# Expert tiles in three tables behind the attention loop, with the last two groups gated between them

### What does this kernel compute?

```python
# second attention: x = x + softmax(mask(leaky_relu(h a1 + (h a2).T))) @ h,   h = layernorm(x)
# then x = x + moe(layernorm(x)):
logits = jnp.einsum('bsd,de->bse', x, gate_w) + gate_b
probs = jax.nn.softmax(logits, axis=-1)
top_probs, top_idx = jax.lax.top_k(probs, 2)
top_probs = top_probs / jnp.sum(top_probs, axis=-1, keepdims=True)
dispatch = jnp.sum(jax.nn.one_hot(top_idx, n_experts, dtype=x.dtype) * top_probs[..., None], axis=-2)
h1 = jnp.einsum('bsd,edh->bseh', x, w1)
h2 = jnp.einsum('bsd,edh->bseh', x, w2)
hidden = jax.nn.silu(h1) * h2
expert_out = jnp.einsum('bseh,eho->bseo', hidden, w3)
return jnp.einsum('bseo,bse->bso', expert_out, dispatch)
```

### Which lines change?

- The last stages become one block with the attention loop. Three tables take the place of one: table 0 (16 tiles, of full tiles from groups 0 to 3) is counted inside the loop, table 1 (16 tiles, groups 0 to 5) and table 2 (the other 47, all groups) between expert tiles. 79 tiles instead of 80.
- Finish, normalisation and gating of groups 6 and 7 are spread over steps 0 to 21 of the expert stage on DVE, ACT and PE; their 16 columns are scattered by GpSimd between the tiles.
- Input and output rings hold 24 tiles instead of 8; the turned input and the output of a tile share PSUM banks 0 and 1. DVE copies the turned inner rows of every tile, as before (`ACT_TURNS = 0`).
- Expert weights are loaded during the loop. All 16 loads of the final sum are issued at once into a buffer for all groups.
- The conditional path stands ahead of the loop, and what was saved for it (`x2_d`, `h_d`, `ab_d`) is gone.

```diff
-        with ExitStack() as c5:      # conditional path: stood behind the loop
+        with ExitStack() as c5:      # now ahead of it
...
-        TILES = K * N // P + NE
-        RING = 8
+        PHASE_AT = (0, 16, 32)
+        PHASE_FROM = (2 * SUP, 3 * SUP, NG)
+        TILES = K * N // P + NE - 1
+        PHASE_TILES = (16, 16, TILES - 32)
+        RING = 24
+        IN_SET, OUT_SET = 2, 4
...
+            def hidden_at(n):
+                return ps[:, 4 if n % 2 == 0 else 7, 0:HID]
+            def out_at(n):
+                return ps[:, (n + 1) % 2, P:2 * P]
+            LATE_TURN, LATE_TAKE, LATE_SCORE = (11, 12), (12, 13), (13, 14)
+            LATE_RANK, LATE_EXP = (16, 19), (17, 19)
...
+            @block.sync
+            def _(sp):
+                sp.wait_ge(m_ready, 2 * NB)
+                # w1, w2, w3 into w12 and w3_s
+                sp.wait_ge(m_ready, 3 * NB)
+                for t in range(TILES):
+                    if t in PHASE_AT:
+                        ph = PHASE_AT.index(t)
+                        sp.wait_ge(tables, ph + 1)
+                        for q in range(2):
+                            sp.wait_ge(near_s[f"scattered{q}"], PHASE_FROM[ph] // 2 * GK * 16)
+                    if t >= RING:
+                        sp.wait_ge(y_out[t % RING // OUT_SET], y_count(t))
+                    at_row = sp.value_load(row0[0:1, t:t + 1], min_val=0, max_val=SLOTS_E - P)
+                    sp.dma_start(xs[:, t % RING, :], xs_d[bass.ds(at_row, P), :]).then_inc(
+                        xs_in[t % RING // IN_SET], 16)
...
             @block.gpsimd
             def _(pool):
                 for n in range(EARLY):
                     gate_scatter(pool, near_s, n, n)
-                for q in range(2):
-                    pool.wait_ge(near_s[f"scattered{q}"], EARLY // 2 * GK * 16)
+                for t in range(TILES):
+                    if t == 16:
+                        gate_scatter(pool, near_s, EARLY, EARLY)
+                        gate_scatter(pool, near_s, EARLY + 1, EARLY + 1)
+                    pool.wait_ge(o_ready, t + 1)
+                    pool.indirect_dma_start(  # o_s of tile t to y_d
...
+                def turn_x(n):   # PE
+                    pe.wait_ge(xs_in[n % RING // IN_SET], ...)
+                    if n >= 2:
+                        pe.wait_ge(xsT_ready, n - 1)
+                        if n >= 5:
+                            pe.wait_ge(o_ready, n - 4)
+                    pe.transpose(ps[:, n % 2, 0:P], xs[:, n % RING, 0:D], ident[:, :]).then_inc(xsT_psum, 1)
...
+                def late(step):  # DVE, behind gate(step - 1) and take_hidden(step - 2)
+                    s, a, b = NSUP - 1, EARLY, EARLY + 1
+                    # steps 0-4 finish both groups; 5 measure; 6-8 gate_root; 9, 10 gate_rows
+                    # steps 11-13 count_table(1, 0..4); 14-17 gate_best, gate_index, gate_hot
+                    # steps 18-21 gate_allot and gate_weigh of a, then b; 21-24 count_table(2, 0..3)
...
+                        if 0 <= k - END_AT < 5:      # in the loop, k = 102 to 106
+                            count_table(0, k - END_AT)
```

More of the change, by code:

```diff
@@ L804, in gate_root @@
             if part == 0:
-                for b in range(g * GB, (g + 1) * GB):
+                for b in range(g * GB, (g + groups) * GB):
                     ch.add(dve.bn_aggr(mv[:, b, :], st6[:, b, :]))
@@ L842, in gate_score @@
             for b in range(GB):
-                last = pe.matmul(ps[:, 6 + n % 2, b * NE:(b + 1) * NE],
+                last = pe.matmul(ps[:, rank_bank(n), b * NE:(b + 1) * NE],
                                  yT[:, n % 2, b * P:(b + 1) * P], gw, start=True, stop=True)
@@ L1103, in _, with sem5, is_far @@
                 dve.wait_ge(bc_ready, 2 * SUP)
-        gates = ctx
+        BIG = 1e30
+        score = view(work, 4 * N, [N], F32, 4)
+        far_m = view(work, 8 * N, [N], BF16, 2)
+        pen = view(work, 8 * N, [N], F32, 4)
+        prob_T = pen
+        ident_bf = sb("ident_bf", [P, P], BF16)
+        with ExitStack() as c5:
+            def sem5(name):
+                return c5.enter_context(nc.semaphore(name))
+            far_b_psum = sem5("far_b_psum")
+            far_b_taken = sem5("far_b_taken")
+            far_mask = sem5("far_mask")
+            far_turned = sem5("far_turned")
+            far_max = sem5("far_max")
+            far_exp = sem5("far_exp")
+            far_pT_psum = sem5("far_pT_psum")
+            far_pT = sem5("far_pT")
+            far_sum = sem5("far_sum")
+            far_done = sem5("far_done")
+            far_chain = sem5("far_chain")
+            FC = 9
+            ps_all = ps[:, :, :].rearrange("p k c -> p (k c)")
+            block = c5.enter_context(nc.Block())
+            def is_far(eng):
+                return eng.value_load(far[0:1, 0:1], min_val=0, max_val=1)
+            @block.scalar
+            def _(act):
+                with act.If(is_far(act) > 0):
+                    with act.Fori(0, NG) as g:
+                        for b in range(GB):
+                            r = g * GB + b
+                            act.wait_ge(far_done, r + 1)
+                            m = mask_v[:, bass.ds(g, 1), :, b * P:(b + 1) * P].rearrange("p o j i -> p (o j) i")
+                            act.activation(far_m.rearrange("p (j i) -> p j i", j=NB), m, ACT.Relu).then_inc(
+                                far_mask, 1)
+                            act.wait_ge(far_max, r + 1)
+                            act.activation(score, score, ACT.Exp, bias=dn[:, 0, 0:1]).then_inc(far_exp, 1)
+                            act.wait_ge(far_pT_psum, r + 1)
+                            act.activation(prob_T, ps_all, ACT.Copy).then_inc(far_pT, 1)
+            @block.tensor
+            def _(pe):
+                with pe.If(is_far(pe) > 0):
+                    with pe.Fori(0, NB) as r:
+                        pe.wait_ge(far_done, r + 1)
+                        for j in range(NB):
+                            last = pe.matmul(ps_all[:, j * P:(j + 1) * P], ab[:, 1, j:j + 1].broadcast_to([P, P]),
+                                             ident[:, :], start=True, stop=True)
+                        last.then_inc(far_b_psum, 1)
+                        pe.wait_ge(far_b_taken, r + 1)
+                        pe.wait_ge(far_mask, r + 1)
+                        for j in range(NB):
+                            last = pe.matmul(ps_all[:, j * P:(j + 1) * P], far_m[:, j * P:(j + 1) * P],
+                                             ident_bf[:, :], start=True, stop=True)
+                        last.then_inc(far_turned, 1)
+                        pe.wait_ge(far_exp, r + 1)
+                        for j in range(NB):
+                            last = pe.transpose(ps_all[:, j * P:(j + 1) * P], score[:, j * P:(j + 1) * P], ident[:, :])
+                        last.then_inc(far_pT_psum, 1)
+                        pe.wait_ge(far_pT, r + 1)
+                        for j in range(NB):
+                            last = pe.matmul(ps[:, 0, 0:D], prob_T[:, j * P:(j + 1) * P], H[:, j, :],
+                                             start=(j == 0), stop=(j == NB - 1))
+                        last.then_inc(far_sum, 1)
+            @block.vector
+            def _(dve):
+                with dve.If(is_far(dve) > 0):
+                    dve.tensor_copy(ident_bf[:, :], ident[:, :]).then_inc(far_done, 1)
+                    with dve.Fori(0, NB) as r:
+                        lk = Chain(dve, far_chain, r * FC)
+                        dve.wait_ge(far_done, r + 1)
+                        dve.wait_ge(far_b_psum, r + 1)
+                        dve.tensor_scalar(score, ps_all, ab[:, 0, bass.ds(r, 1)], None,
+                                          ALU.add).then_inc(far_b_taken, 1)
+                        dve.wait_ge(far_b_taken, r + 1)
+                        lk.link(dve.scalar_tensor_tensor(score, score, SLOPE1, score, ALU.mult, ALU.max))
+                        dve.wait_ge(far_turned, r + 1)
+                        lk.link(dve.tensor_scalar(pen, ps_all, BIG, -BIG, ALU.mult, ALU.add))
+                        lk.link(dve.tensor_tensor(score, score, pen, ALU.add))
+                        lk.link(dve.tensor_reduce(dn[:, 1, 0:1], score, AX_X, ALU.max))
+                        dve.tensor_scalar(dn[:, 0, 0:1], dn[:, 1, 0:1], -1.0, None, ALU.mult).then_inc(far_max, 1)
+                        dve.wait_ge(far_exp, r + 1)
+                        lk.link(dve.tensor_reduce(dn[:, 2, 0:1], score, AX_X, ALU.add))
+                        lk.link(dve.reciprocal(dn[:, 3, 0:1], dn[:, 2, 0:1]))
+                        dve.wait_ge(far_sum, r + 1)
+                        xr = X[:, bass.ds(r, 1), :].rearrange("p o d -> p (o d)")
+                        lk.link(dve.tensor_scalar(wz[:, 0:D], ps[:, 0, 0:D], dn[:, 3, 0:1], None, ALU.mult))
+                        lk.link(dve.tensor_tensor(xr, xr, wz[:, 0:D], ALU.add))
```

(279 more changed lines are left out.)

532 lines of the change are left out of this document (86 added, 446 removed).

### What does the profiler show before the change?

How to read it: one execution, slowest core, us unless ns; L and a number is a source line. 1 busy time by engine, 2 the same in 40 slices (tenths; PEclk the granted TensorE clock), 3 DMA queues, 4 the chain that set the end, 5 groups by cost and what they waited for, 6 DMA issues and landing times. The chain is left out here.

```text
span 1341.2 us, 23703 instructions
## 1 busy us (share of the span) xinstructions
PE 1007.3 (75%) x5701; PEld 691.9 (52%) x5701; DVE 1050.3 (78%) x4305; ACT 780.9 (58%) x1299; POOL 465.1 (35%) x420
## 2 busy tenths in 40 slices
PE   2699999367777777777777748999999922599980
PEld 1455555266666666666666647444444311366650
DVE  5758787989999999999999983879898946144433
ACT  1567777367777777777777703665555500255540
POOL 0000000275556666655555500000415042355550
PEclk9899999589999999999999967999999975699995
DMA  5289999699999000000000031000000006122226
GB/s 168 91 319 388 383 377 357 120 208 208 206 202 199 2 0 0 0 0 0 0 0 0 0 94 33 1 1 0 23 11 31 3 32 206 45 68 73 66 54 188
DMA packets 137692, 139.30 MB, mean 104 GB/s; under 512 B 7733, under 2 KB 117113, under 8 KB 137632
## 3 DMA queue, kind: packets, MB, share of 16 engines
q1 hardware_dynamic: 124576, 125.91, 35.2%
q0 software_dynamic: 4608, 8.47, 1.9%
q10 hardware_dynamic: 8448, 4.20, 1.1%
HBM read 85.43 MB, written 54.17 MB: 104 GB/s over the span
## 5 line engine op out<-in xcount | busy, mean ns | idle before, releaser
L614 POOL TENSOR_TENSOR work<-work 128x512 f32<-128x512 f32 x240 | 302.1, 1270 | 207.7 <-ACT work L571 202.8
L655 DVE SCALAR_TENSOR_TENSOR work<-ps,work 128x128 f32<-128x128 f32 x928 | 282.7, 345 | 0.2 <-issue 0.2
L541 PE MATMUL ps<-ident,work 128*128 128x128 f32 x960 | 154.0, 290 | 154.5 <-ACT work L580 150.5
L549 PE MATMUL ps<-wz,work 128*128 128x128 f32 x1920 | 246.7, 281 | 3.5 <-DVE X L671 2.2
L1232 PE MATMUL ps<-work 128*128 128x512 f32 x512 | 231.9, 602 | 10.0 <-DVE work L1337 9.7
L549 PEld LDWEIGHTS ps<-wz,work 128*128 128x128 f32 x1920 | 233.1, 195 | 7.3 <-issue 2.5
L680 DVE BATCH_NORM_STATS2 ps<-work 128x6 f32<-128x128 f32 x960 | 217.0, 293 | 3.7 <-ACT work L580 3.6
L571 ACT ACTIVATE work<-work 128x512 f32<-128x512 f32 x240 | 150.9, 630 | 103.6 <-DVE work L655 82.4
L541 PEld LDWEIGHTS ps<-ident,work 128*128 128x128 f32 x960 | 102.9, 143 | 199.5 <-ACT work L580 116.3
L1167 ACT ACTIVATE work<-mask 128x1024 bf16<-128x1024 int8 x128 | 133.6, 1055 | 87.6 <-DVE work L1337 86.2
L316 PE MATMUL ps<-work,conn 128*128 128x385 bf16 x1024 | 174.8, 331 | 7.5 <-DVE conn L385 5.8
(11 more groups left out here) (227 smaller groups left out, 964.3 us busy)
## 6 DMA issues: line engine op xcount, KB each, us to landing
work<-in_adj_dram SPq DMA_DIRECT2D x128, 512.0 KB, 5.8
xs_d<-work SPq DMA_DIRECT2D x36, 1040.0 KB, 16.9
work<-xs_d SPq DMA_DIRECT2D x80, 65.0 KB, 1.8
mask<-in_L_ffn_w_dram SPq DMA_DIRECT2D x2, 2048.0 KB, 11.5
mask<-y_d ACTq DMA_DIRECT2D x16, 256.0 KB, 5.5
x_d<-X SPq DMA_DIRECT2D x1, 2048.0 KB, 9.0
h_d<-work SPq DMA_DIRECT2D x1, 2048.0 KB, 8.7
out_dram<-X SPq DMA_DIRECT2D x8, 256.0 KB, 5.3
```

The lines of the kernel that those rows point to most:

```text
L541: last = pe.transpose(ps[:, 4 + g % 2, b * P:(b + 1) * P], sN[:, g % 4, b, :], ident[:, :])
L549: last = pe.matmul(ps[:, g % 4, b * D:(b + 1) * D], sT[:, g % 4, b, :], wz[:, :], start=True, stop=True)
L614: pool.tensor_tensor(hN[:, rows(g), :], hN[:, rows(g), :], tN[:, g % 2, :, :], ALU.add).then_inc(g_ready, 1)
L655: ins = dve.scalar_tensor_tensor(hN[:, g * GB + b, :], ps[:, g % 4, b * D:(b + 1) * D], y, c100, ALU.mult, ALU.add)
```

### What were the times without the change?

| | value |
|---|---|
| time, median of 3 | 1345.29 us (1344.39 to 1346.05) |
| the profiled execution's own time | 1343.01 us |
| its span | 1341.2 us |
| PE, PEld busy in the span | 1007.3 us (75%), 691.9 us (52%) |
| DVE, ACT, POOL busy in the span | 1050.3 us (78%), 780.9 us (58%), 465.1 us (35%) |
| mean granted TensorE clock | 0.928 |

### What happened to the run time?

The kernel now needs 4.7% less time.

| | before | after |
|---|---|---|
| time, median of 4 runs | 1345.32 us | 1282.22 us (1281.05 to 1283.80) |
| ratio to before, 95% interval | | 0.9532 (0.9516 to 0.9549) |
| span of the profiled execution | 1341.2 us | 1281.5 us |
| mean granted TensorE clock | 0.928 | 0.948 |

The kernel is 63.1 us faster (59.7 us in the two spans, as the profiled execution of the kernel before was a quick one, 1343.0 us). The work is nearly the same, as the first part of the page of the changed kernel shows: engine, busy time, share, instructions.

The account below looks back on a forecast made before the run. The serial gap behind the attention loop, 74 us to the first expert tile, was to be overlapped with tiles: tile 0 near 1092, tile 32 near 1160, tiles drained 1243, tail about 26, sum 1270; with DVE-chain allowance 1278 us, range 1260 to 1302.

Parts of the forecast that it names:

- the sum: Whole kernel: tile 0 near 1092, tile 32 near 1160, 1243 after the drain, then the tail; 1270 us of span against 1341.2.
- The loop ends later: Attention loop's end: conditional block moved ahead adds 8 us and count_table inside adds 3, so tile 0 is turned near 1092.
- The shared steps: First 25 expert steps: about 28 us of late DVE work spread over them makes each about 2.1 us instead of 1.8.
- The stop at tile 32: Tile 32 needs the last scatters, 16 late columns at 1.27 us after step 18's allotment: a few us' wait, start near 1160.
- The steady tiles: Other 47 tiles: 1.7 us each because a ring of 24 loads further ahead than 8; 80 us, plus 3 to drain, 1243.
- GpSimd does not bound: GpSimd in the expert stage: 111 columns at 1.27 us from about 1090, done by 1232, so it sets no bound.
- The tail: From the last scatter to the end: loses the stage border and shrinks from 33 us to about 26.
- The allowance of 8 us: Added for dependent DVE chains that stretch the shared steps, raising the forecast from 1270 to 1278 us.
- Slower tiles through shared PSUM banks: Expert tiles: shared banks or interleaved DVE chains lengthen every tile to 2.9 us, 79 take 229, end near 1352; slower: chance 0.03.

### Why was the prediction right?

The forecast was 1278 us, range 1260 to 1302; measured were 1282.2 us against 1345.3. The mechanism held; several terms of the sum were off, and that the total came out this near is in part luck, as told below.

**The main cause** is that the finish, gating, tables and scatters of the last two groups no longer stand between the attention loop and the experts but run between the first tiles. The first tile was turned at 1092.2 us instead of 1155.4. With this overlap alone undone, and everything else of the change kept, the kernel took 1317.7 us, so it is worth 35.5 of the 63.1 us. The other 26 us to 28 us are, by the positions in the traces of that run and of the kernel before, an earlier first tile (8.6 us), a shorter way from the first to the last tile (10.7 us, with one tile less and fewer short waits for input) and the end behind it (6.0 us). They were not taken apart by a run each.

**The loop ends later** (forecast: 8 us for the conditional block ahead of it, 3 us for the table inside it). The sum was right, 10.8 us against 11, because the two misses cancelled. The loop's first multiply of the mask began 5.7 us later (834.2 instead of 828.5), 2.3 less than forecast, and its last long matmul run ended 257.8 us after that instead of 252.6, 5.1 us more, 2.1 above the forecast. The table's own instructions on VectorE, between 1033.8 and 1044.9, take 4.7 us, so it is likely the source of the 5.1; no run left it out. Tile 0 was forecast near 1092 and turned at 1092.2; that this came out so exactly is luck.

**The shared steps** (forecast 2.1 us each for 25 steps while VectorE also does the late work). The first 25 took 53.8 us, 2.15 us each; the next six took 12.4 us, 2.06 us each and not yet the 1.7 of the later tiles. The pace was right; the reason given, VectorE's 28 us of added work, is only part of it. VectorE was nearly full in two stretches, while it normalised and counted the second table, and while it weighed the last group and counted the third. These are its windows in the changed kernel (length, busy and count, clock, DMA share, GB/s):

```profile
1109.50:1121.00 11.50, 10.78 (x43) 1.00 0.16 52
1141.00:1151.00 10.00, 9.48 (x31) 1.00 0.15 47
```

Between them (1121 to 1141) it was busy for 11.7 of 20 us and waited for silu on ScalarE. The gating needs one exponential for each late group, the tiles need silu, and each change of function shows as an ACT_TABLE_LOAD of 1.28 us, twice for each group, 5.1 us in all. The whole kernel before has four such loads, the changed one eight. The timelines of ScalarE and then VectorE have the first of the two pairs of loads and VectorE's wait behind it:

```profile
1129.98 1.28 ACT L893 ACT_TABLE_LOAD   x1
1131.27 0.20 ACT L893 ACTIVATE work<-work 128x4 f32<-128x4 f32 x1
1131.38 0.26 ACT L1385 ACTIVATE mask<-ps 128x128 f32<-128x128 f32 x1
1131.66 1.28 ACT L1391 ACT_TABLE_LOAD   x1
1132.96 0.38 ACT L1391 ACTIVATE mask<-ps 128x256 f32<-128x256 f32 x1
```

```profile
1133.37 0.42 DVE L1752 TENSOR_TENSOR mask<-mask,ps 128x256 f32<-128x256 f32 x1 [2.11 <-ACT mask L1391]
```

The four steps around the two pairs, from tile 18 to tile 22, took 3.0, 2.8, 2.7 and 2.4 us. The prediction had no term for these loads; no run moved them, so what they cost is not shown. With ScalarE doing 25 of VectorE's copies the stretch from tile 0 to tile 31 was 3.2 us shorter in the trace (62.9 against 66.2 us), and the time fell too little to be called a change (1280.2 us). TensorE's own scores of a late group lengthen two steps more; in tile 14's, the changed kernel's PE timeline has eight matmuls of 0.96 us in all between two tiles' work:

```profile
1118.79 0.71 PE L1567 MATMUL ps<-mask 128*128 x4 [0.17 <-issue]
1119.33 0.96 PE L852 MATMUL ps<-work,conn 128*128 128x16 f32 x8
1120.14 0.31 PE L1533 MATMUL ps<-ident,mask 128*128 128x128 f32 x1
1121.00 1.12 PE L1539 MATMUL ps<-mask 128*128 x2 [0.54 <-DVE mask L1752]
```

How the 12.6 us by which this stretch exceeds 31 steps of 1.73 us split between the three engines was not tried.

**The stop at tile 32** (forecast: a few us, start near 1160). Right in kind, too small: it was turned at 1165.6, 7.3 us after tile 31. With the 16 late columns begun 11.6 us later on GpSimd the kernel took 10.6 us more, so this chain of 1.27 us a column sets it. It began at 1137.4, behind the weights of group 6 (ready on VectorE at 1136.4), and not behind the allotment one step earlier (1135.3), from which the forecast counted. The last column was issued at 1157.7 and landed 3.9 us later, the slowest of the 16; the read was issued 0.9 us behind that and the tile turned after 3.1 more.

**The steady tiles** (forecast 1.7 us each, since 24 slots load further ahead than 8). 1.73 us measured, against 1.85 with 8 slots in the otherwise same kernel. What the prediction did not see is the ring's larger part: the early tiles run while GpSimd is still scattering columns, their outputs pile up, and only a deep ring lets TensorE go on. With 8 slots the kernel took 1311.6 us, 29.3 us more, of which 5.6 us are the pace.

**GpSimd does not bound** (forecast: done by 1232). At the end it does not: from about 1190 on it waits 0.4 to 1.1 us before most outputs and its last one ends at 1255.3. In the middle it does, twice over: it holds tile 32, and with rings of 8 it holds tiles 8 and 24.

**The tail** (forecast 26 us instead of 33). 27.2 us from the last scatter to the end. The border went, 8.2 to 1.2 us; but from the first read to the end it took 25.0 us instead of 23.6, and the first sum, which now waits for four reads instead of two, began 6.9 us behind the first issue instead of 3.7.

**The allowance of 8 us** that raised the sum from 1270 to 1278 was put on dependent VectorE chains in the shared steps. The 25 steps took only 1.3 us more than the forecast 52.5, and their end is not what tile 32 waited for. The misses lay elsewhere. Against the sum's 1243 + 26 = 1269, the span is 12.5 us longer: 5.6 at tile 32, 5.7 from there to the last scatter (88.7 us instead of 83: 81.5 instead of 80 to the last tile's turn, 7.2 instead of 3 behind it), 1.2 in the tail behind that scatter (27.2 instead of 26). These three misses have the same sign, and an allowance made for another reason took most of them: that part of the near hit is luck.

**Slower tiles through shared PSUM banks** (the strongest way to end slower: 2.9 us a tile). It did not happen; the steady step is as short as before, 1.63 us for every second tile.

### What carries over to other kernels?

When a serial tail is mostly one group's latency, start the consumers on the groups that are done and count only what is sure for them; here that was worth 35 us, though the engines had practically the same work to do. Then look for the engine whose queue both the old and the new stream share: its chain sets the next stop, and the ring must hold as many items as pile up behind it, not as many as hide one transfer. If a pace fits the forecast, test its reason all the same: taking 25 copies, some 8 us, off the engine that seemed loaded shortened the stretch by only 3.2 us. And where work is interleaved, look for functions that alternate on ScalarE: four table loads of 1.28 us came in with it here, four in the whole kernel before and eight after.

### What did the runs show of the hardware?

TensorE's clock changed sides in the same stretch. These are the PE windows from 1111 to 1139 us, the kernel before and then the changed one:

```profile
1111.00:1139.00 28.00, 7.01 (x42) 0.50 0.79 243
```

```profile
1111.00:1139.00 28.00, 24.95 (x147) 1.00 0.27 75
```

Before, PE had been idle from 1083 to 1116, was busy for 7.0 of the 28 us, and the granted clock was 0.50, the lower of its two levels (1.2 GHz); after, it was busy for 25.0 of the 28 us and stayed at the upper one (2.4 GHz). The Trainium skill ("TensorE: Matmul & The Clock Gate", Part 1: The HAM clock gate) says that the default is the throttled state and that activity releases it; both rows agree. Even the stop of 5.2 us at tile 32 brought the lower level back, as two PE windows behind it show:

```profile
1165.60:1169.40 3.80, 3.67 (x10) 0.50 0.42 110
1169.40:1173.40 4.00, 4.00 (x21) 1.00 0.43 121
```

The turn behind the stop took 0.48 us instead of 0.27, and tile 33 followed after 3.71 us instead of 1.7, so this stop cost about 2 us more than the wait itself.

A conditional block that is not taken seems not to be free. ScalarE's timelines at the loop's start, the kernel before and then the changed one, have the idle time at that border in brackets:

```profile
828.52 5.86 ACT L1167 ACTIVATE work<-mask 128x1024 bf16<-128x1024 int8 x6 [0.62 <-PEq L944]
```

```profile
834.20 3.90 ACT L1369 ACTIVATE work<-mask 128x1024 bf16<-128x1024 int8 x4 [5.81 <-PEq L1100]
```

With the block moved ahead of the loop, PE, DVE and ScalarE are all idle from 828.4 to 834.2, 5.8 us, while the same border without it had cost 0.6 us. No run took the block out alone.
